# Attention by masked 32x32 products on TensorE, and another slot order in the last stage

## The diff under test

The projections swap their operands for q and k, which come out with features on partitions (two heads by 64) and chosen tokens in a row; v comes out with tokens on partitions. Scores are made on TensorE for blocks of 8 batches by 4 slots, 32 rows against 32 columns; VectorE keeps the entries in which the two batches agree (a mask of constants), sums them into 4 columns, and TensorE turns these for the softmax. The weights, turned back, are spread into masked 32x32 blocks, and the weighted values are products with these blocks. Heads are worked in two groups of four pairs, interleaved with projections and output products. ScalarE and VectorE share the evictions, and GpSimd's part is only the layer norm's bias on res. In the last stage each engine's slot order changes: on TensorE the turning of the quantised tile goes ahead of that of the new one; on ScalarE a silu goes ahead of the turned tile's copy and the scaling follows each gate or state more closely; on VectorE the parts of the quantisations are spread between those of the two steps. Semaphore counts and constants follow.

```diff
@@ -1060,8 +1062,8 @@
             dve.wait_ge(sg("lsum"), 2 * d + 1)
             dve.reciprocal(lrec[:, e], lsum[:, e]).then_inc(sg("lsum"), 1)
             dve.wait_ge(sg("lsum"), 2 * d + 2)
-            dve.tensor_tensor(prep[:, e], lgs[:, e].unsqueeze(2).to_broadcast([P, 8, CAP, NH]),
-                              lrec[:, e].unsqueeze(2).unsqueeze(3).to_broadcast([P, 8, CAP, NH]), ALU.mult)\
+            dve.tensor_tensor(prep[:, e], lgs[:, e].unsqueeze(3).to_broadcast([P, 8, NH, CAP]),
+                              lrec[:, e].unsqueeze(2).unsqueeze(3).to_broadcast([P, 8, NH, CAP]), ALU.mult)\
                .then_inc(sg("prep"), 1)
         def empty(dve, d):
...
@@ -1165,52 +1167,30 @@
             gathered_upto(pe, NT // 2 - 1)
             gathered_upto(pe, NT // 2 - 2)
             pe.wait_ge(sg("gt_built"), 4)
...
+            for m in range(4):
+                project(pe, m)
+            score_products(pe, 0)
+            project(pe, 4)
+            scores_turned(pe, 0)
+            project(pe, 5)
+            project(pe, 6)
+            weights_turned(pe, 0)
+            project(pe, 7)
+            score_products(pe, 1)
             pe.wait_ge(sg("ld_wo"), 16)
...
+            weighted(pe, 0)
+            outputs(pe, 0)
+            scores_turned(pe, 1)
+            outputs(pe, 1)
+            outputs(pe, 2)
+            weights_turned(pe, 1)
+            outputs(pe, 3)
+            weighted(pe, 1)
+            for m in range(4, NP_):
+                outputs(pe, m)
+            pe.wait_ge(sg("ao_act"), NP_)
+            pe.wait_ge(sg("ao_dve"), NP_)
             for u in range(NT + 2):
                 if u < NT:
                     if u >= 4:
...
@@ -1228,6 +1208,100 @@
             for g in range(FIRST):
                 turned(pe, g)
+        def chosen_tokens(k, h, at, n):
+            return hgt[:, k, h + NH * at:h + NH * (at + n):NH] if at + n < NT * P // NH else hgt[:, k, h + NH * at::NH]
+        def project(pe, m):
+            if m >= 4:
+                pe.wait_ge(sg("qk_dve" if m % 2 else "qk_act"), (m - 4) // 2 + 1)
+            for x in range(2):
+                for j in range(2):
+                    h = 2 * m + j
+                    for k in range(KB):
+                        mm = pe.matmul(bank[4 + m % 4][64 * j:64 * j + 64, 256 * x:256 * x + 256],
+                                       wqkv[:, h, k, DH * x:DH * x + DH], chosen_tokens(k, h, 0, 256),
+                                       start=(k == 0), stop=(k == KB - 1))
+            mm.then_inc(sg("qk_ps"), 1)
+            if m >= 4 and m % 2 == 0:
+                pe.wait_ge(sg("vt"), m // 2 - 1)
+            for hf in range(2):
+                for j in range(2):
+                    h = 2 * m + j
+                    for s in range(2):
+                        for k in range(KB):
+                            mm = pe.matmul(bank[2 + m // 2 % 2][64 * s:64 * s + 64,
+                                                               256 * (m % 2) + 128 * hf + 64 * j:][:, 0:DH],
+                                           chosen_tokens(k, h, 128 * hf + 64 * s, 64), wqkv[:, h, k, 2 * DH:3 * DH],
+                                           start=(k == 0), stop=(k == KB - 1))
+            if m % 2:
+                mm.then_inc(sg("v_ps"), 1)
+        def pair_block(G, hf, m, j):
+            return (2 * hf + j) * HG + m
+        def score_products(pe, G):
+            pe.wait_ge(sg("qk_act"), 2 * G + 2)
+            pe.wait_ge(sg("qk_dve"), 2 * G + 2)
+            if G:
+                pe.wait_ge(sg("pblk"), 1)
+            for hf in range(2):
+                for m in range(HG):
+                    for r in range(4):
+                        for j in range(2):
+                            e = slice(P * hf + 32 * r, P * hf + 32 * r + 32)
+                            at = 32 * (HG * hf + m)
+                            mm = pe.matmul(bank[j][32 * r:32 * r + 32, at:at + 32],
+                                           qk[64 * j:64 * j + 64, HG * G + m, 1, e], qk[64 * j:64 * j + 64, HG * G + m, 0, e],
+                                           start=True, stop=True)
+            mm.then_inc(sg("score_ps"), 1)
+        def scores_turned(pe, G):
+            pe.wait_ge(sg("att"), 4 * G + 4)
+            for hf in range(2):
+                mm = pe.transpose(bank[0][0:32, P * hf:P * hf + P],
+                                  att[G][:, 2 * HG * hf:2 * HG * (hf + 1)].rearrange("p a c -> p (a c)"), ident)
+            mm.then_inc(sg("att_t"), 1)
+        def weights_turned(pe, G):
+            pe.wait_ge(sg("pt"), 5 * G + 5)
+            for hf in range(2):
+                mm = pe.transpose(bank[1][:, 32 * hf:32 * hf + 32], pt[G][0:32, P * hf:P * hf + P], ident[0:32, 0:32])
+            mm.then_inc(sg("pt_t"), 1)
+        def weighted(pe, G):
+            if G == 0:
+                pe.wait_ge(sg("vt"), NP_ // 2)
+            pe.wait_ge(sg("pblk"), G + 1)
+            for hf in range(2):
+                for m in range(HG):
+                    for j in range(2):
+                        for r in range(4):
+                            e = slice(32 * r, 32 * r + 32)
+                            at = 256 * G + 32 * (2 * m + hf)
+                            mm = pe.matmul(bank[4 + r][64 * j:64 * j + 64, at:at + 32], vt[e, HG * G + m, hf, j, :],
+                                           pblk[G][e, pair_block(G, hf, m, j)].rearrange("p t c -> p (t c)"),
+                                           start=True, stop=True)
+            mm.then_inc(sg("av_ps"), 1)
+        def out_bank(m, j):
+            return bank[(2 if m < HG or m % 2 else 0) + j]
+        def outputs(pe, m):
+            if m % HG == 0:
+                pe.wait_ge(sg("avt_act"), 2 * (m // HG) + 2)
+                pe.wait_ge(sg("avt_dve"), 2 * (m // HG) + 2)
+            if m >= 1:
+                old = m - 1 if m <= HG else m - 2
+                pe.wait_ge(sg("ao_act"), old + 1)
+                pe.wait_ge(sg("ao_dve"), old + 1)
+            for k in range(KB):
+                for s in range(2):
+                    for j in range(2):
+                        mm = pe.matmul(out_bank(m, j)[64 * s:64 * s + 64, 256 * k:256 * k + 256],
+                                       wo[64 * j:64 * j + 64, m, k * P + 64 * s:k * P + 64 * s + 64],
+                                       avt[64 * j:64 * j + 64, m], start=True, stop=True)
+            mm.then_inc(sg("ao_ps"), 1)
...
@@ -1249,33 +1323,28 @@
                 act.wait_ge(sg("gb_turned"), g + 1)
                 if g >= 4:
                     act.wait_ge(sg("hg_ps"), g - 3)
...
+                act.copy(gbt[g % 4].rearrange("p s (t c h) -> p (s t) h c", t=2, h=NH),
+                         bank[g % 2][:, 0:2 * P].rearrange("p (t h c) -> p t h c", h=NH, c=CAP))\
                    .then_inc(sg("gb_copied"), 1)
                 if g >= 1 and on_act(g - 1):
                     gathered(act, g - 1)
             gathered(act, NT // 2 - 1)
...
+            for m in (0, 2, 4):
+                projected(act, m)
+            expo_scores(act, 0)
+            projected(act, 6)
+            for r in range(2):
+                weighted_copy(act, 0, r)
+            ao_out(act, 0)
+            ao_out(act, 1)
+            expo_scores(act, 1)
+            ao_out(act, 2)
+            ao_out(act, 3)
+            for r in range(2):
+                weighted_copy(act, 1, r)
+            for m in range(HG, NP_):
+                ao_out(act, m)
             for u in range(NT):
                 act.wait_ge(sg("ao_t"), u + 1)
                 if u >= 4:
...
@@ -1297,13 +1366,97 @@
             for g in range(2):
                 z_high(act, g)
+        def projected(act, m):
+            act.wait_ge(sg("qk_ps"), m + 1)
+            act.activation(qk[:, m, 0], bank[4 + m % 4][:, 0:256], ACT.Identity, bias=vec[:, BQ + m:BQ + m + 1])
+            act.activation(qk[:, m, 1], bank[4 + m % 4][:, 256:512], ACT.Identity, bias=vec[:, BK + m:BK + m + 1])\
+               .then_inc(sg("qk_act"), 1)
+        def projected_dve(dve, m):
+            dve.wait_ge(sg("qk_ps"), m + 1)
+            dve.tensor_scalar(qk[:, m, 0], bank[4 + m % 4][:, 0:256], vec[:, BQ + m:BQ + m + 1], None, ALU.add)
+            dve.tensor_scalar(qk[:, m, 1], bank[4 + m % 4][:, 256:512], vec[:, BK + m:BK + m + 1], None, ALU.add)\
+               .then_inc(sg("qk_dve"), 1)
+        def values(dve, a_):
+            if a_ == 0:
+                dve.wait_ge(sg("ld_bv"), 16)
+            dve.wait_ge(sg("v_ps"), a_ + 1)
+            dve.tensor_tensor(vt[:, 2 * a_:2 * a_ + 2], bank[2 + a_ % 2][:].rearrange("p (m f j d) -> p m f j d", m=2, f=2, j=2),
+                              bv[:, 2 * a_:2 * a_ + 2].unsqueeze(2).to_broadcast([P, 2, 2, 2, DH]), ALU.add)\
+               .then_inc(sg("vt"), 1)
+        def own_scores(dve, G):
+            dve.wait_ge(sg("score_ps"), G + 1)
+            blocks = [pblk[G].rearrange("p (f j m) t c -> p j f m t c", f=2, j=2)[:, j] for j in range(2)]
```

(173 more changed lines are left out.)

149 lines of the change are left out of this document (20 added, 129 removed).

## What the kernel has to compute

```python
def _forward(x, Wg, Wq, bq, Wkv, bkv, Wo, bo, ln_g, ln_b):      # L2_ffn; 64 tokens, 64 batches
    n_head, cap = 16, s_len // n_head                          # 16 experts, 4 tokens each
    probs = softmax(h @ Wg)
    _, idx = top_k(transpose(probs), cap); idx = sort(idx)
    hg = take_along_axis(h, idx)                               # the chosen tokens
    q = einsum('hbcd,hde->hbce', hg, Wq) + bq
    k, v = split(einsum('hbcd,hde->hbce', hg, Wkv) + bkv)
    att = einsum('hbid,hbjd->hbij', q, k) * scale              # 4 x 4 per expert and batch
    p = softmax(att, axis=1)                                   # over the batches
    av = einsum('hbij,hbjd->hbid', p, v)
    ao = einsum('hbid,hde->hbie', av, Wo) + bo
    y = t + zeros.at[b, idx].add(ao)
    return layernorm(y) * ln_g + ln_b

def step(h, z_t):                                              # L3_cond, 64 steps
    gate = sigmoid(h @ Wh.T + z_t @ Wz.T + b)
    return tanh(h * leak + gate * z_t)

def _bitlinear(x, w):                                          # L3_ffn: down(silu(gate) * up)
    return einsum(_act_quant(x), _weight_quant(w))             # rows scaled by their largest value
```

## The kernel as it stood

| what | value |
|---|---|
| time, median of 3 runs (lowest, highest) | 975.27 us (974.43, 975.43) |
| the profiled execution's own time, its span | 978.51 us, 976.7 us |
| granted TensorE clock, mean | 0.966 |
| PE busy | 841.5 us (86%), 16,787 instructions |
| DVE busy | 706.3 us (72%), 2,172 instructions |
| ACT busy | 627.8 us (64%), 1,289 instructions |
| POOL busy | 73.0 us (7%), 87 instructions |
| the chain that ended last | PE 35%, DVE 25%, ACT 15%, issue 10%, POOL 2% |

### Profiler output for the unedited kernel

The page is one execution under the profiler, slowest core; times in us unless marked ns, Lnnn a source line. Parts: engine busy times, 40 slices in busy tenths (PEclk is TensorE's granted clock), DMA queues, the critical chain, the costliest instruction groups (busy, mean ns, idle before and its releaser), DMA issues.

```text
span 976.7 us, 40447 instructions
## 1 busy us (share of the span) xinstructions
PE 841.5 (86%) x16787; PEld 700.8 (72%) x16818; DVE 706.3 (72%) x2172; ACT 627.8 (64%) x1289; POOL 73.0 (7%) x87
## 2 busy tenths in 40 slices
PE   6999669999999999999999898958667788888875
PEld 3444569999999999999998797824555555565653
DVE  2346457777777777777777587765979999999993
ACT  2545636666666666666665455338786788888885
POOL 0000000000000000000000000771000111111110
PEclk9999979999999999999999999969978999999997
DMA  9500000000000000000000022003000000000001
GB/s 331 204 1 0 3 1 4 4 2 0 0 0 0 0 0 0 0 0 0 0 1 4 3 113 95 1 1 130 1 1 2 2 23 21 21 11 21 21 22 33
DMA packets 10500, 26.34 MB, mean 27 GB/s; under 512 B 1088, under 2 KB 7488, under 8 KB 9280
## 3 DMA queue, kind: packets, MB, share of 16 engines
q1 hardware_dynamic: 10432, 25.38, 7.1%
HBM read 21.18 MB, written 4.19 MB: 26 GB/s over the span
## 4 chain that ended last, share of the span: by engine, by line
PE 35%; DVE 25%; ACT 15%; issue 10%; POOL 2%; DVEq 1%; DMA 1%; ACTq 1%; SPq 0%
PE bank L625 17%; PE bank L669 7%; PE bank L1697 3%; ACT area_x L1746 3%; PE bank L1178 2%; ACT area_s L1737 2%; DVE shi L820 2%; DVE h L817 2%; ACT area_s L707 2%; POOL h L1405 2%; ACT tc L714 2%; ACT area_x L1731 1%; DVE area_x L1815 1%; DVE area_x L845 1%; DVE res L862 1%
## 5 line engine op out<-in xcount | busy, mean ns | idle before, releaser
L625 PE MATMUL bank<-shi,area_h 128*128 128x64 f16 x4096 | 200.0, 194 | 8.7 <-DVE shi L820 8.7
L625 PE MATMUL bank<-area_x,area_w 128*128 (+1 forms) x6144 | 202.3, 194 | 4.7 <-issue 3.6
L625 PEld LDWEIGHTS bank<-shi,area_h 128*128 128x128 f16 x4096 | 189.8, 99 | 10.9 <-DVE shi L820 9.6
L625 PEld LDWEIGHTS bank<-area_x,area_w 128*128 128x128 f16 x6144 | 191.4, 98 | 6.1 <-issue 5.5
L707 ACT ACTIVATE area_s<-bank,tiny 128x256 f32<-128x256 f32 x256 | 107.0, 468 | 113.8 <-PE bank L625 112.5
L625 PE MATMUL bank<-slo,area_h 128*128 128x64 f16 x2048 | 138.9, 194 | 0.0
L625 PEld LDWEIGHTS bank<-slo,area_h 128*128 128x128 f16 x2048 | 126.7, 99 | 0.0
L669 PE MATMUL bank<-area_x,area_w 128*128 128x256 f16 x576 | 72.9, 277 | 19.7 <-DVE area_x L845 17.1
L817 DVE SCALAR_TENSOR_TENSOR h<-area_s,tc 128x128 f32 (+1 forms) x128 | 37.3, 291 | 59.2 <-ACT tc L714 59.2
L802 DVE SCALAR_TENSOR_TENSOR area_s<-area_s 128x128 f32<-128x128 f32 x128 | 36.8, 288 | 53.6 <-ACT area_s L707 53.6
L1645 PE MATMUL bank<-area_w,area_x 128*128 128x512 bf16 x225 | 59.9, 383 | 17.0 <-ACT area_x L1769 11.1
(11 more groups left out here) (260 smaller groups left out, 1687.3 us busy)
## 6 DMA issues: line engine op xcount, KB each, us to landing
h<-in_xt SPq DMA_DIRECT2D x8, 512.0 KB, 12.4
out_xt<-res SPq DMA_DIRECT2D x16, 256.0 KB, 2.5
area_w<-in_wqkv SPq DMA_DIRECT2D x1, 3072.0 KB, 11.2
area_x<-in_low SPq DMA_DIRECT2D x8, 256.0 KB, 11.8
h<-in_wh SPq DMA_DIRECT2D x2, 1024.0 KB, 14.5
h<-in_wx SPq DMA_DIRECT2D x2, 1024.0 KB, 15.7
area_s<-in_wsm SPq DMA_DIRECT2D x2, 768.0 KB, 8.1
area_h<-in_wo SPq DMA_DIRECT2D x1, 1024.0 KB, 11.3
```

What stands on the lines that cost most here:

```text
L625: mm = pe.matmul(gbank(l, s)[:, b * N:(b + 1) * N], w[:, k, b * P:(b + 1) * P], src(k), start=False, skip_group_check=True, stop=(last and ...
```

## Timing with the edit

The kernel now needs 2.9% more time.

The changed kernel takes 1003.67 us (median of 4 runs, 1002.76 to 1005.94) against 975.35 us before: a ratio of 1.029, 95% interval 1.0275 to 1.0306. It is slower by 28 us, where 963 us was forecast.

The account below looks back on a forecast made before the run. GpSimd's products were taken to bound the attention's middle, and the vector engine to be 92% busy in the last stage. 975.3 - 4 (attention) - 8 (last stage) = 963 us, range 948 to 976.

Parts of the forecast that it names:

- The change acts in two places: Whole kernel: attention from expert projections to turning back gains about 4 us, the last stage 8 us.
- The projections: Attention: projections on TensorE grow from 21 to about 24 us, because the value part has short columns.
- The small products: Attention: four sets of 64 two-pass products on TensorE, about 4.5 us a set with some overlap, 18 us in all.
- 42 ns a pass: Attention: assumed time of each small-product pass on TensorE, from 12 small ones taking 0.51 us.
- The output products: Attention: eight output products of about 1.4 us each, 11 us.
- the waits for the second group's softmax and the copies: Attention: waiting for the second group's softmax and for copies, about 3 us.
- the 1.1 us that the forecast used: Attention: ScalarE's eviction time, used with TensorE's own work to estimate about 1.4 us per output product.
- The path to the other side that was named: Attention: small products don't overlap, 80 ns a pass, 10 us a set, 22 us later; about 985 us; chance of slower 0.12.
- 4 us less: Attention, expert projections to turning back of outputs: net gain of about 4 us, 668 us against 672.4.
- The last stage: Last stage: new order puts independent reductions in the vector engine's waits, gaining 8 us over some 30 slots.
- half of VectorE's idle time: Last stage: 0.28 us gained per 7.1 us slot, out of about 0.56 us idle.

## Review

### Why the prediction was wrong

The forecast was 963 us and the time 1003.67 us. The main cause of the measured outcome is a part of the change that the prediction did not price at all: the layer norm's bias, which ScalarE added to res in an idle stretch (7.71 us from 611.75 us on, with 20 us of idle time behind it), was moved to GpSimd as two operations of 4096 columns, 10.7 us each. They start at 559.67 us, under the last steps of the third layer's recurrence, and while each runs one operation of VectorE with its inputs in SBUF takes 8.9 us in place of 0.3 us. The recurrence is the chain that everything behind it waits for, so the router's last softmax comes 19.7 us late. With the bias back on ScalarE the kernel took 981.64 us, 22 us less; the kernel before with this bias on GpSimd alone took 997.63 us, 21 us more than its 976.37 us; with the bias on GpSimd in 64 pieces of 128 columns it took 982.51 us. Together these show that the cost is one of long GpSimd operations held against VectorE, and not one of work moved onto the chain or of bytes.

Point by point:

- "The change acts in two places" is the step that failed. It put the bias's move to GpSimd at nothing, without a reason, and asked only what left the chain. GpSimd had been idle for 492.5 us, so the two operations started as soon as the wait in front of them allowed, 52 us before ScalarE began this work in the kernel before, in a stage that the diff hardly touches otherwise. The emptied queue is not what let them start so early: in the kernel before, with the bias ahead of all of GpSimd's attention work, they started at the same place, 559.84 us. The 19.7 us are 17.8 us of held operations and 1.9 us that no run separates; TensorE, short of work meanwhile, had a granted clock of 0.76 in the 20 us behind them, against 1.00 before.
- The projections were to grow from 21 to 24 us. They take 43.2 us. The rate of a pass was wrong above all. The q and k products now stream the chosen tokens as moving operand with a step of 16 columns of 4 bytes, and a pass of 256 columns takes 451 ns (eight passes of one head alone in 3.61 us) where neighbouring columns give sixteen passes in 1.78 us, with two heads side by side. With neighbouring columns (other tokens than the reference asks for, so a measurement and no remedy) the kernel took 968.67 us, 13 us less. The projections still take 29 us then, so the forecast was 5 us low apart from the step. The v products make up 14 us of that, 1.75 us a pair; what they are bound by was not tried.
- The small products were to cost 18 us in four sets. They cost 6.4 us: 1.22 us for each set of scores, and 1.6 us and 2.4 us for the weighted values, 10 to 19 ns a pass. The 42 ns a pass were taken from twelve f16 products of 64 columns on the full array, which do not show what products of 32 columns on different 32-row and 64-row parts of it cost.
- The output products were to cost 11 us and the waits for the second group's softmax and the copies 3 us. They cost 14.3 us and 11.1 us. The output products ran at a granted clock of about 0.52; in the run with one head's q and k left out, two pairs' output products took 1.09 us each at 0.95 and two 1.99 us each at 0.50, which is the 1.2 GHz level. Most of TensorE's waits end with a step of the softmax, a copy or an eviction on VectorE or ScalarE; 1.94 us in the midst of the first weighted values end with nothing that the profile shows. Together these two terms came out 11 us over the forecast, about as much as the small products came out under it. No run changes this part alone. (The rows give ScalarE's eviction as 0.96 us, 3.85 us for four, not the 1.1 us that the forecast used.)
- The path to the other side that was named, small products that do not overlap, was thus the wrong risk. The place was right, since the attention did come out slower: from the first projection to the turning back it takes 76.5 us against 60.5 us, 16 us more, where 4 us less was forecast. The q and k products' step alone is 13 us of it.
- The last stage was to give 8 us, by half of VectorE's idle time. It gives 11.8 us in the trace, and the kernel before with this order alone took 964.53 us against 976.37 us. The mechanism was right and the size somewhat low: the slot went from 7.0 to 6.5 us between 800 and 900 us, of which VectorE's idle time gave 0.24 us, near the 0.28 us forecast, and its busy time about as much again with the same 22 operations. The likely reason is in the timeline before: an operation that needs the result of the one in front starts 0.04 us behind the end of that one's record (840.23 us against 840.19 us), and one that does not need it starts 0.09 us ahead of that end (840.43 us against 840.52 us). The new order sets more independent ones side by side.

By these runs the change splits into +22.0 us (bias on GpSimd, 1003.67 against 981.64 us), +13.0 us (step of the moving operand, 981.64 against 968.67 us), +4.1 us (the rest of the attention, 968.67 us against 964.53 us with the last stage's order alone) and -11.8 us (that order, 964.53 against 976.37 us). These are differences of one row of kernels, so they add up to its ends by construction; what checks the largest of them on its own is the kernel before with the bias on GpSimd alone, 21 us slower.

### What to carry to other kernels

When work moves to an idle engine, ask where in time it will now start, which is where its wait allows and not where its work stood in the program before, and what runs on the other engines there. A long elementwise operation on GpSimd should not lie under a chain of VectorE operations with two inputs in SBUF; where it must, cut it into pieces, as those of 128 columns did here. When the operands of a product are swapped, look at the step of the new moving operand: a gathered layout can double the time of each pass. Price small products from products of their own shape and type. And count the waits between the stages of a short chain one by one: here they cost more than the small products themselves.

### What the runs showed of the hardware

Two GpSimd operations of 10.6 and 10.8 us held two VectorE operations with both inputs in SBUF, of 0.3 us elsewhere, to 8.89 us and 8.91 us; each was let go about 1.5 us before GpSimd's record ends (568.88 us against about 570.4 us). The profile shows the held time as busy time of VectorE. Between the two, a two-input operation ran in 0.29 us, and a one-input one, f32 to f16, was held to 0.96 us, until 570.54 us, just past the end of the first GpSimd record. Why that one was held when the two-input one was not is not shown. The Trainium skill, "SBUF — State Buffer", section "SBUF: two separate sides", says that the port pair that GpSimd and VectorE share is "an exclusive lock, not a bandwidth split", also against VectorE operations with two SBUF inputs. By that rule a held operation waits for the end of a GpSimd operation and no longer. The traces agree but for the last 1.5 us of GpSimd's records: 8.9 us under 10.7 us operations, at most 0.34 us too long beside pieces of 0.6 us.

With a step of 64 bytes in the moving operand, eight TensorE passes of 256 f32 columns on one column half took 3.61 us, 451 ns each; with neighbouring columns, sixteen passes over two column halves took 1.78 us. The step also shows in each record: 609 ns in place of 379 ns (medians of the q and k products). The same page's section "Door 1: The DMA port swizzle" has a note on 16-byte lines in SBUF, by which each access that crosses to a new line pays a penalty. Columns 64 bytes apart cross to a new one each time; the run agrees in direction, and the size here is a factor of two. Other steps were not tried.

64 score products of 64 rows by 32 columns, 128 passes, took 1.22 us, 9.5 ns a pass, at a granted clock of 1.00 in that stretch, which is the 2.4 GHz level.
